# Products of zeros on TensorE in five waits of a two-layer gated attention and experts kernel

### Which function is being tuned?

```python
x = x + jnp.tanh(g_xattn[0]) * _L0_xattn_ref(_layernorm(x), ctx_768, Wq, Wk, Wv, Wout, bout)   # 8 heads of 128, softmax
x = x + jnp.tanh(g_ffn[0]) * _L0_ffn_ref(_layernorm(x), Wr, W1, W3, W2)      # top 2 of 8 experts, 320 slots each
x = x + jnp.tanh(g_xattn[1]) * _L1_xattn_ref(_layernorm(x), ctx_768, Wq, Wk, Wv, Wo, bo)       # 16 heads of 64, softmax
x = x + jnp.tanh(g_ffn[1]) * _L1_ffn_ref(_layernorm(x), w_router, w_gating, w_gate, w_up, w_down)  # all 8 experts, mixed
return x
# both experts: (silu(xe @ Wgate) * (xe @ Wup)) @ Wdown, hidden width 512
```

### What does the change do?

A helper issues n products of the zero tile, each with 512 columns, into a bank that the next real work there starts afresh. It is called in five places on TensorE: at the end of `dispatch` (16 products), in `experts0` after the first transposes (8), in `combine` before each of the two turns of the rows (6 and 6), in `attention1` after the scores of the first two batches (12 and 7), and in `experts1` before the first transposes (20). No wait is added or removed. The zero tile moves from the first block to memory that lives through the program.

```diff
--- before.py
+++ after.py
@@ -106,6 +106,12 @@
         eng.wait_ge(sem, value)
 
 
+def keep_busy(pe, g, bank, n):
+
+    for _ in range(n):
+        pe.matmul(g.psum[:, bank, :], g.warm[:, 0:P], g.warm[:], start=True, stop=True)
+
+
 class Steps:
 
 
@@ -184,7 +190,7 @@
         var_eps = c.sb("ln_var0", [P, TT])
         rstd = c.sb("ln_rstd0", [P, TT])
         gates_raw = c.sb("gates_raw", [P, 4])
-        warm = c.sb("warm", [P, F], BF16)
+        warm = g.warm
         table = c.sb("table", [P, TT])
 
         loaded = {n: c.sem("a_ld_" + n) for n in ("x", "ctx", "wq", "wk", "wv", "wout", "small")}
@@ -1138,6 +1144,7 @@
                 free(j)
                 value_product(pe, g, j - VALUES, slot(j)).then_inc(pe_done, 1)
             fold(QK_B, wkT, wqT, 1)
+            keep_busy(pe, g, 6, 16)
 
 
 def experts0(core, g, io):
@@ -1415,6 +1422,7 @@
 
             pe.sem_inc(result_done, 1)
             transposes(0, 0)
+            keep_busy(pe, g, 5, 8)
             turns(step, pe)
             for f in range(FT):
                 down(E // 2, -1, f)
@@ -1579,6 +1587,7 @@
                                        g.ctxT[:, b * half_keys:(b + 1) * half_keys])
                 last.then_inc(pe_done, 1)
             for d in range(2):
+                keep_busy(pe, g, 6 + d, 6)
                 turn(d)
 
 
@@ -1792,6 +1801,8 @@
                         last = matmul3(pe, g.psum[:, bank, 0:(z - a) * M], q,
                                        g.keys1[:, b, a:z, :].view("p h k -> p (h k)"))
                     last.then_inc(scores_done, 1)
+                if b < 2:
+                    keep_busy(pe, g, 6, (12, 7)[b])
                 if old:
                     pe.wait_ge(v_lo, b - 1)
                     wait(pe, x_done, b - 1)
@@ -2150,6 +2161,7 @@
                                            hid[(i - 1) % 2][:, f, half(d)], start=f == 0, stop=f == FT - 1)
                         last.then_inc(down_done, 1)
 
+            keep_busy(pe, g, 5, 20)
             for t in range(TT):
                 pe.wait_ge(xn_done, t + 1)
                 last = pe.transpose(turned_ps(t // HT)[:, t % HT * P:(t % HT + 1) * P], xn[:, t, :], g.ident[:])
@@ -2187,6 +2199,7 @@
     g.ident = core.sb("ident", [P, P])
     g.zeros = core.sb("zeros", [P, 4 * D])
     g.minus_half = core.sb("minus_half", [P, TT])
+    g.warm = core.sb("warm", [P, F], BF16)
     g.bias0 = core.sb("bias0", [P, D])
     g.bias1 = core.sb("bias1", [P, D])
     g.gates = core.sb("gates", [P, 4])
```

### What did one profiled run look like?

The page is one execution under the profiler, slowest core; times in us unless marked ns, Lnnn a source line. Parts: engine busy times, 40 slices in busy tenths (PEclk is TensorE's granted clock), DMA queues, the critical chain, the costliest instruction groups (busy, mean ns, idle before and its releaser), DMA issues. The chain is left out here.

```text
span 558.9 us, 9071 instructions
## 1 busy us (share of the span) xinstructions
PE 485.8 (87%) x2964; PEld 432.3 (77%) x2964; DVE 397.3 (71%) x827; ACT 316.3 (57%) x687; POOL 268.7 (48%) x253
## 2 busy tenths in 40 slices
PE   8879999999999779469897865886668999999996
PEld 5769999999999777459796654775646888888885
DVE  3868888788788462467694775899549778777776
ACT  3646666666666335556662624777236656666652
POOL 0617655656857462245443732877412353355410
PEclk9979999999999867699897956999769999999999
DMA  9122000000000033356722463333000422332101
GB/s 244 46 79 56 1 1 2 2 1 2 15 6 1 11 82 103 88 153 188 210 58 53 111 174 113 91 90 91 2 0 4 131 95 95 94 94 85 44 5 38
DMA packets 48824, 38.56 MB, mean 69 GB/s; under 512 B 4111, under 2 KB 41551, under 8 KB 48783
## 3 DMA queue, kind: packets, MB, share of 16 engines
q1 hardware_dynamic: 42775, 33.19, 20.2%
q10 hardware_dynamic: 4984, 2.75, 1.9%
q0 software_dynamic: 1024, 2.10, 1.2%
HBM read 28.76 MB, written 9.27 MB: 68 GB/s over the span
## 5 line engine op out<-in xcount | busy, mean ns | idle before, releaser
L663 POOL TENSOR_TENSOR sb_weights<-sb_weights,sb_rden 128x616 f32<-128x616 f32 x64 | 77.7, 1213 | 41.5 <-DVE sb_rden L816 41.3
L2068 DVE TENSOR_TENSOR sb_fhidden<-sb_fsilu,ps_all 128x512 f32<-128x512 f32 x64 | 43.8, 685 | 31.0 <-ACT sb_fsilu L1998 27.6
L1876 POOL TENSOR_TENSOR sb_fws_lo<-sb_expert_w,sb_fws_hi 128x512 fp32r<-128x512 f32 x22 | 33.6, 1527 | 65.8 <-ACT sb_fws_hi L1873 65.6
L803 DVE TENSOR_REDUCE sb_neg_max<-ps_all 128x1 f32<-128x616 f32 x64 | 51.0, 797 | 11.3 <-PE ps_all L80 10.9
L1998 ACT ACTIVATE sb_fsilu<-ps_all 128x512 f32<-128x512 f32 x64 | 38.1, 597 | 33.8 <-PE ps_all L80 33.0
L787 ACT ACTIVATE sb_weights<-ps_all,sb_neg_max 128x616 f32<-128x616 f32 x64 | 50.6, 790 | 5.2 <-DVE sb_neg_max L803 5.2
L2055 DVE TENSOR_TENSOR sb_fhid_lo<-sb_fhidden,sb_fhid_hi 128x512 fp32r<-128x512 f32 x64 | 52.7, 823 | 0.8 <-ACT sb_fhid_hi L1986 0.7
L78 PE MATMUL ps_all<-sb_xn2T_hi,sb_fws_hi 128*128 128x512 f32 x128 | 51.1, 400 | 2.3 <-DVE sb_fhidden L2068 2.2
L1216 POOL TENSOR_TENSOR sb_ews_lo<-sb_expert_w,sb_ews_hi 128x512 fp32r<-128x512 f32 x23 | 29.4, 1289 | 47.0 <-ACT sb_ews_hi L1249 45.6
L80 PE MATMUL ps_all<-sb_xn2T_hi,sb_fws_lo 128*128 128x512 f32 x128 | 50.1, 392 | 0.0
L79 PE MATMUL ps_all<-sb_xn2T_lo,sb_fws_hi 128*128 128x512 f32 x128 | 50.1, 392 | 0.0
(11 more groups left out here) (317 smaller groups left out, 1564.2 us busy)
## 6 DMA issues: line engine op xcount, KB each, us to landing
sb_expert_w<-in_L_ffn_W_dram SPq DMA_DIRECT2D x24, 256.0 KB, 4.1
sb_vraw<-values SPq DMA_DIRECT2D x8, 576.0 KB, 4.2
sb_spread<-mix SPq DMA_DIRECT2D x8, 512.0 KB, 4.4
values<-sb_vstage SPq DMA_DIRECT2D x8, 308.0 KB
sb_expert_w<-in_L_ffn_w_gate_dram SPq DMA_DIRECT2D x8, 256.0 KB, 4.3
sb_expert_w<-in_L_ffn_w_up_dram SPq DMA_DIRECT2D x8, 256.0 KB, 4.7
sb_expert_w<-in_L_ffn_w_down_dram SPq DMA_DIRECT2D x8, 256.0 KB, 5.2
expert_in<-sb_zeros SPq DMA_DIRECT2D x8, 160.0 KB, 7.8
```

Source lines behind the costliest of these rows:

```text
L663: pool.tensor_tensor(w, w, rden[:, u % 4:u % 4 + 1].to_broadcast([P, KEYS]), ALU.mult).then_inc(norm_done, 1)
L803: dve.tensor_reduce(neg_max[:, s % 2:s % 2 + 1], scores(s), AX.XY, ALU.max, negate=True).then_inc(max_done, 1)
L2068: dve.tensor_tensor(hidden[u % 2][:], silu[u % 2][:], up_bank(u, 1), ALU.mult).then_inc(mult_done, 1)
```

### How long did it take before?

| | |
|---|---|
| median of three runs | 555.97 us (555.88 to 557.42) |
| profiled execution, its own time | 560.6 us |
| its span in the profile | 558.9 us |
| mean granted TensorE clock in it | 0.917 |
| PE busy | 485.8 us (87%) |
| DVE busy | 397.3 us (71%) |
| ACT busy | 316.3 us (57%) |
| POOL busy | 268.7 us (48%) |

### What was expected?

The prediction took TensorE's half clock at the heads of stages, where TensorE sets the pace, as the only thing to gain from. Its terms summed as 0.7 + 1.8 + 0.5 = 3.0 us less, giving 553.0 us, range 550.0 to 556.6 us.

### Did it help?

Faster: a run takes 0.82% less time than it did.

The changed kernel took 553.15 us (median of 20 runs, 549.24 to 556.08), the kernel before 558.32 us in 20 runs on the same chips (553.35 to 563.58). The ratio is 0.9918, with a 95% interval of 0.9895 to 0.9941: 4.6 us less, 3.3 to 5.9. The three runs of before that were known at the start had a median of 555.97 us, so the time's closeness to the forecast flatters it; the difference is the better measure.

What follows compares the result with a forecast made beforehand.

Steps and rivals of the forecast that it cites:

- The mechanism: Whole kernel: the change removes no work and can only pay through TensorE's clock, which falls from 2.4 to 1.2 GHz after pauses.
- The price of a zero: All added products on TensorE: each product of zeros costs 0.24 us at full clock, 0.47 us at half.
- When the clock falls: TensorE before the change: clock falls about 3.4 us into the border's empty stretch and near 404.2 us at the last experts' head.
- Border and first experts, 0.7 us: Border and first experts: 16 and 8 zeros let the first unit end about 0.9 us earlier, 0.7 us counted.
- Last experts, 1.8 us: Last experts' head: 20 zeros take 4.7 us inside a 6.59 us wait; routers' and first products at full clock, 1.8 us less.
- the sparse transposes of the rows: Last experts' head: transposes leave the clock's hold uncertain for 3 us, yet 1.8 us less was expected.
- Combining and attention, 0.5 us: Combining and second attention: zeros lift the clock, rows come about 1 us late, first two batches' scores return 1.5 us; 0.5 us less.
- The slower end: Combining: clock stays half, 12 zeros cost up to 5.6 us less 1.0 us wait, scores' 12 overrun by 2.9 us; about 561 us.

### Why was the prediction right in sign and size, and where its terms were not?

**The main cause.** The change makes the kernel 4.6 us faster (3.3 to 5.9) because TensorE enters two stages at 2.4 GHz and not at 1.2 GHz: the second attention and the last experts. Over 20 runs of the changed kernel the mean granted clock is 0.945 to 0.962, over 34 of before 0.911 to 0.937. With no new products, only the zero tile moved, it is 0.914 to 0.931, and the kernel took 558.41 us against 557.82 us before.

In the traces, the stretch from the first scores to the eighth batch's max takes 48.4 to 49.0 us in the four kernels without combining's and the attention's zeros, and 46.3 us with both sets; the delay ahead of it is 0.6 us, so about 1.9 us net. Up to the start of the last experts' block it is 64.0 to 65.4 us against 61.7 and 61.8 us, about 2.5 us net. The further 0.6 us lie at the attention's end, where the clock is at half from 387.7 to 391.1 us in the changed kernel and from 390.6 to 397.4 us before; with only the zero tile moved it was short there as well, so chance may have its part in them. At the last experts, the first silu comes 14.15 us after the block's start with the 20 zeros (three traces) and 15.8 to 16.3 us without (five). The turned mix weights come at 27.0 us in two of the three and 28.4 us in the third, against a mean of 28.7 us without: 0.3 to 1.7 us. Behind them the block's rest takes 127.8 us in five traces and 128.3 to 129.0 us in three, with and without the zeros, for a reason that was not looked for; so the whole block took 154.8, 156.0 and 156.7 us with the 20 zeros and 155.9 to 157.1 us without. These sums, 2.2 to 4.2 us, cover the lower part of the measured interval; the rest of the 4.6 us is not placed in a stage. The profiled pair by itself shows 2.0 us behind the first added product, all of it in the second attention.

Neither place carries it alone. With only combining's and the attention's zeros the kernel took 554.95 us, 1.7 us less (0.3 to 3.1); with only the others 554.40 us, 3.6 us less (2.2 to 5.1). The parts add to 5.3 us, the whole gave 4.6.

**The mechanism: right.** The prediction said that no work is removed and that a held clock is all that can pay. The same 128x462 product takes 0.75 us in the first scores before and 0.47 us after. The Trainium skill, "TensorE: Matmul & The Clock Gate", section "What's actually happening", says the array's clock is gated according to how busy TensorE has been recently. With that rule the trace agrees: during the first six zeros ahead of combining's turn, right behind a run of real products, the granted clock rose from half to full, at 329.6 us in the changed kernel.

**The price of a zero: right at full clock.** 0.24 us was taken at full clock; 12 took 2.76 us and 20 took 4.48 us, both inside their waits. At half clock 0.47 us was taken, and the zeros that ran there start 0.43 us apart.

**When the clock falls: one reading was off.** The prediction put the fall at the border 3.4 us into the empty stretch. The trace before has TensorE's last product near 223.9 us and the fall at 226.75 us, 2.9 us in. Nothing in the sum hung on it.

**Border and first experts, 0.7 us: the term that the traces do not bear out.** The forecast: with 16 zeros at the border and 8 more the first experts' first unit runs at full clock, ends 0.9 us earlier, and 0.7 us of that stay. The first unit did get faster, and the lead grew further than forecast: the third expert's rows are turned 6.84 us after the first product with the zeros, 8.36 to 8.68 us without. But the stage does not visibly keep it. From the first product to combining's start it took 69.07 and 67.43 us with the zeros, 66.98 to 68.70 us without. TensorE's waits for the loads of expert rows rose from 6.6 to 7.9 us without the zeros to 8.6 and 8.1 us with them. The loads are issued earlier too, but ever less so: the fifth expert's 18.2 and 17.9 us after the first product against 19.4 to 20.7 us, the last one's 46.5 and 45.1 us against 45.8 to 46.6. Ahead of the last expert's rows TensorE then waits 3.7 and 2.7 us with the zeros, 0 to 2.8 us without. The timed runs leave it open: with the border's and first experts' zeros beside the 20 the kernel took 554.40 us, with the 20 alone 555.51 us. The means are 1.3 us apart, give or take 1.5, so 0.7 us is neither shown nor excluded.

**Last experts, 1.8 us: right at the first silu, smaller behind it.** The first silu gains 1.9 us. In the two traces with a held clock 1.7 us remain at the mix. In the profiled execution of the whole change only 0.5 us remain against before, since the clock fell at about 411.5 us, when TensorE had paused for the first silus. In all three traces with combining's zeros it fell between 411 and 417 us, in none of the other five; whether the zeros bring that about or chance was not settled. With the 20 zeros alone the kernel took 555.51 us, 2.2 us less (0.5 to 3.8). The prediction feared that the sparse transposes of the rows would lose the clock. The granted clock stayed 1.00 through them in all three traces; TensorE was busy 2.58 of 4 us in that window of the changed kernel. The Trainium skill, "TensorE: Matmul & The Clock Gate", section "Part 4: PE-mode transpose", says transposes don't count as activity in the same way. The clock here survived them behind 4.5 us of zeros, so no run shows a cost of that.

**Combining and attention, 0.5 us: right in kind, mis-sized.** The forecast: six zeros lift the half clock, the rows come 1 us late, and the scores give 1.5 us back. The lift happened during the first six (three traces), the delay was 0.6 to 0.9 us. The lift is not the zeros' alone: with only the zero tile moved the clock rose at the same place, 0.9 us behind the last product of keys, but fell again 1.6 us before the first scores, which then ran at half clock. So the zeros also pay by keeping up what the products of keys have begun. What was too small was the return: 1.5 us at the first batch alone, and 2.5 us by the eighth with the 19 products, as each batch's chain through VectorE and GpSimd then starts earlier. The term was 1.9 us up to the eighth batch, and not 0.5. The first 12 zeros carry most: with them alone, the stretch to the eighth max is 46.8 us; the 19 further ones bring it to 46.3 us. With the 19 alone it is 48.4 us, as 12 of them run for 4.14 us at half clock and overrun their wait.

**The slower end** (clock half through combining, about 561 us) didn't occur: the keys' products run straight into the zeros, and that run lifted the clock in three traces of three.

**The sum.** Forecast 0.7 + 1.8 + 0.5 = 3.0 us less. The stages show about 0 + 0.3 to 1.7 + 1.9, up to 2.5 with the attention's end. The errors of two terms cancelled, and that the time came out at 553.15 us for 553.0 forecast is in part luck: the forecast started from 556.0 us, and before's 20 runs have 558.32. The timed difference was 4.6 us, of which the single traces leave a part without a place.

### What carries over to other kernels?

Fill a wait with zeros where TensorE sets the pace of what comes after, and price them at the clock they will meet. A filling may even stand where there is hardly a wait, if it extends a run of work and keeps the clock up until the next: 12 zeros that delayed TensorE by 0.6 to 0.9 us returned 2 us. Ahead of a stage that waits for loads all along, as the first experts do, expect little: a lead of 1.5 to 1.8 us at the third expert could not be seen at the stage's end. Judge such a change by many runs and by stage lengths from one landmark to the next, not by two spans.

### What did the runs show of the hardware that was not expected?

The clock's falls differ from one execution to the next in code that is the same, and the stages' lengths with them. Up to the border's last copy, which no experiment changed, the eight traces took 219.8 to 223.9 us, and one kernel's runs scatter over 10 us (before: 553.35 to 563.58). Two thirds of the 6.1 us between the first two spans was that.

The fall can come after the pause that earned it. In the changed kernel's second attention TensorE stood still from about 383.6 to 386.5 us, kept full clock, and fell to half at about 387.7 us, one microsecond into its next work; with combining's zeros alone it fell at about 341 us, likewise one microsecond into work. The gap is short, but the half-clock stretch behind it lasted to about 391 us. In the kernel before, the fall in the like pause came inside it, at about 390.6 us, 1.9 us after TensorE's last transpose.
